# Thirteen idle matmuls taken from four places in TensorE's program and thirteen put at three others

## What was changed

The table of idle matmuls is rewritten; nothing else is. Unit 2 loses nine that stood at the claim of `dt` 1, behind the wait for `dt_ok`, and gets three ahead of that wait. Unit 3 loses one ahead of the wait of `dtp` and gets five ahead of the data wait of `pj` 0 and five ahead of the wait for `dt_ok`. Unit 5 loses two at `h112`, the last FFN one at its first `cw` tile.

```diff
-AWAKE = {('A', 0, 'T', 0): 1, ('A', 0, 'qkv', 0): 2, ('H', 0, 0, 0, 'g'): 30, ('B', 2, 'dt', 0, 1): 9,
-         ('B', 3, 'dtp', 0, 0): 1, ('B', 5, 'h112', 0, 0): 2, ('H', 1, 1, 3, 'cw'): 1}
+AWAKE = {('A', 0, 'T', 0): 1, ('A', 0, 'qkv', 0): 2, ('H', 0, 0, 0, 'g'): 30, ('B', 2, 'dt', 0, 0): 3, ('B', 3, 'pj', 0, 0): 5,
+         ('B', 3, 'dt', 0, 0): 5}
```

## The computation

```python
x = L0_attn_x
x = _layernorm(x + _L0_attn_ref(x, ...))   # qkv, running sums of exp(k)*v and exp(k), swiglu FFN of width 1024
x = _layernorm(x + _L0_ffn_ref(x, ...))    # base projection + 6 low-rank experts, top 2
x = _layernorm(x + _L1_attn_ref(x, ...))   # see below
x = _layernorm(x + _L1_ffn_ref(x, ...))    # 8 experts of width 176, top 2, and a shared one of 352

# _L1_attn_ref, the part around the change
proj = hidden_states @ in_proj_w.T                       # the tiles "pj" of the kernel
conv = silu(conv_b + sum of 4 taps of proj * conv_w)     # X
dt = softplus(einsum('blhp,hp->blh', X, dt_w) + dt_b)    # "dtp", then dt
decay = exp(dt[..., None] * -exp(A_log))                 # dt spread over the channels: the tiles "dt"
drive = dt[..., None] * Bp * X
s = decay * s + drive                                    # a scan along the sequence
y = Cp * states + Dp * X
out = (y * sigmoid(hidden_states @ gate_proj_w.T)) @ out_proj_w.T
```

## Where the time went without the edit

| | |
|---|---|
| time, median of 3 runs | 353.26 us (352.56 to 353.84) |
| profiled execution, its own time | 351.51 us |
| its span, slowest core | 349.3 us (cores: 347.8 to 349.3) |
| TensorE matmul busy | 324.2 us (93%) |
| VectorE busy | 297.1 us (85%) |
| ScalarE busy | 268.7 us (77%) |
| GpSimd busy | 136.9 us (39%) |
| granted TensorE clock, mean of a core | 0.991 to 1.000 of full speed |
| matmuls on zeros (L730) | 66 |

### Its profile

How to read it: one execution, slowest core, us unless ns; L and a number is a source line. 1 busy time by engine, 2 the same in 40 slices (tenths; PEclk the granted TensorE clock), 3 DMA queues, 4 the chain that set the end, 5 groups by cost and what they waited for, 6 DMA issues and landing times.

```text
span 349.3 us, 7060 instructions; the slowest of 8 cores (347.8 to 349.3 us)
## 1 busy us (share of the span) xinstructions
PE 324.2 (93%) x2482; PEld 227.0 (65%) x2482; DVE 297.1 (85%) x805; ACT 268.7 (77%) x519; POOL 136.9 (39%) x176
## 2 busy tenths in 40 slices
PE   8898989999999999999998987888988999999994
PEld 3665878886676565566875753565856766667871
DVE  4789988898999858869989999999988998787763
ACT  3789979999988687697488787978654898875462
POOL 2215475638331672452461242412372322325234
PEclk9899999999999999999999999999999999999998
DMA  6993046435130040030052004001011010000010
GB/s 137 280 329 135 3 121 222 135 114 189 32 92 0 2 120 1 3 60 2 3 110 40 2 0 93 1 0 32 0 28 35 9 26 0 1 2 2 2 46 17
DMA packets 24955, 21.17 MB, mean 61 GB/s; under 512 B 17832, under 2 KB 23464, under 8 KB 24408
## 3 DMA queue, kind: packets, MB, share of 16 engines
q1 hardware_dynamic: 24920, 20.72, 21.2%
HBM read 15.99 MB, written 0.52 MB: 47 GB/s over the span
## 4 chain that ended last, share of the span: by engine, by line
DVE 35%; PE 29%; ACT 16%; issue 9%; POOL 6%; DMA 3%; SPq 1%; POOLq 0%; DVEq 0%; ACTq 0%
DVE X L1549 6%; PE bank L720 6%; PE bank L713 5%; PE bank L715 5%; PE bank L714 5%; ACT L1054 4%; PE bank L725 3%; DVE kqv L1482 3%; DVE sg L1502 3%; DMA X<-in_wpack_dram 2%; DVE Wl L1417 2%; DVE drive L1594 2%; DVE bn L1319 2%; DVE kqv L1463 2%; DVE tok L1332 2%
## 5 line engine op out<-in xcount | busy, mean ns | idle before, releaser
L1716 POOL TENSOR_TENSOR hTl<-sg,hTh 128x256 f16<-128x256 f32 (+5 forms) x76 | 63.8, 841 | 122.4 <-ACT hTh L1156 122.0
L1054 ACT ACT_TABLE_LOAD x44 | 56.5, 1283 | 0.8
L713 PE MATMUL bank<-yTh,Wh 128*128 128x256 f16 (+1 forms) x180 | 55.5, 308 | 1.6 <-DVE drive L1588 1.3
L715 PE MATMUL bank<-yTh,Wl 128*128 128x256 f16 (+1 forms) x180 | 55.4, 308 | 0.0
L714 PE MATMUL bank<-yTl,Wh 128*128 128x256 f16 (+1 forms) x180 | 55.4, 308 | 0.0
L1147 ACT ACTIVATE sg<-bank 128x256 f32<-128x256 f32 (+5 forms) x76 | 32.2, 426 | 23.2 <-PE bank L715 11.8
L720 PE MATMUL bank<-Wh,hTh 128*128 128x256 f16 (+1 forms) x184 | 44.4, 273 | 2.9 <-ACT hTh L1156 2.7
L720 PE MATMUL bank<-Wl,hTh 128*128 128x256 f16 (+1 forms) x184 | 44.3, 272 | 0.0
L1549 DVE SCALAR_TENSOR_TENSOR X<-pj,sm,X 128x256 f32<-128x256 f32 (+1 forms) x72 | 42.9, 604 | 1.5 <-ACT X L1217 1.0
L1156 ACT ACTIVATE hTh<-sg 128x256 f16<-128x256 f32 (+5 forms) x76 | 34.5, 455 | 10.3 <-DVE sg L1511 5.8
L1502 DVE SCALAR_TENSOR_TENSOR sg<-bank,sg 128x256 f32<-128x256 f32 (+5 forms) x76 | 35.4, 470 | 6.1 <-ACT sg L1147 3.2
(11 more groups left out here) (207 smaller groups left out, 865.2 us busy)
## 6 DMA issues: line engine op xcount, KB each, us to landing
xa<-in_x_dram SPq DMA_DIRECT2D x8, 256.0 KB, 6.7
mine_y<-in_wpack_dram SPq DMA_DIRECT2D x2, 1024.0 KB, 9.2
pj<-in_wpack_dram SPq DMA_DIRECT2D x1, 1024.0 KB, 8.8
X<-in_wpack_dram SPq DMA_DIRECT2D x1, 1024.0 KB, 9.9
tok<-in_x_dram SPq DMA_DIRECT2D x4, 256.0 KB, 4.3
tok<-in_x_dram SPq DMA_DIRECT2D x2, 512.0 KB, 3.8
drive<-in_wpack_dram SPq DMA_DIRECT2D x1, 1014.0 KB, 12.1
pj<-in_wpack_dram SPq DMA_DIRECT2D x1, 896.0 KB, 7.6
```

Of the source, the lines that this page charges most:

```text
L713: pe.matmul(dst, lhs[0], rhs[0], start=first, stop=False, skip_group_check=True)
L715: return pe.matmul(dst, lhs[1], rhs[0], start=False, stop=last, skip_group_check=True)
L1054: act.preload_act_table_set(functions)
L1716: pool.tensor_tensor(hTl[0:m, n % HR, 0:cols], sg_of(which, u, i)[0][0:m], hTh[0:m, n % HR, 0:cols], ALU.subtract).then_inc(h_lo, 1)
```

## On the chip

Change in run time: +0.38%.

The changed kernel takes 354.23 us (median of 7 runs; without one disturbed run of 368.02 us they lie from 353.85 to 354.60) against 353.26 us before. The ratio is 1.0038, with a 95% interval of 1.0020 to 1.0055. The forecast was 352.8 us, at most 354.0.

A forecast was written before the change was run, and what follows sets the result against it. From 205 to 240 us the chain runs mostly over VectorE, so what counts is when it can begin unit 2's drive. 353.26 - 0.44 = 352.8 us, between 351.5 and 354.0.

The forecast's parts named there:

- The nine stood on the chain for 1.96 us and three come back; the dt matmuls come 1.3 us earlier.: Unit 2's dt: nine idle matmuls cost 1.96 us, three ahead of the wait about 0.65; dt matmuls about 1.3 us earlier.
- VectorE can follow by 0.44 us only, and that is the gain.: Unit 2's drive: VectorE works on other steps until 212.41 us and idles only 0.44 us before it; chain gain 0.44 us.
- The five at unit 3's pj start pj 0.6 us late, which is absorbed.: Unit 3's pj: five run after the bank wait, 1.1 us less 0.44; pj some 0.6 us later, next waits should absorb it.
- The five at unit 3's dt take 1.1 us of an idle 1.34 us and cost nothing.: Unit 3's dt: five idle matmuls take 1.1 us of TensorE's idle 1.34 us, at no cost.
- The other three removals lie in slack.: The three other idle matmuls taken away were claimed to lie in slack; no size given.
- A gain in clock from the ten of unit 3 hardly reaches the metric.: 235 to 240 us: cores 2 and 4, granted 0.69 and 0.71, ended no later than the slowest core at 1.00.
- The strongest other side, the gap before unit 3's pj grows and the clock falls there.: TensorE's gap before unit 3's pj grows from 1.3 to over 2 us, clock falls to 1.2 GHz: 354.5 us; slower 0.17.

## Review

### Why the prediction was wrong

Two instructions and one length of time are needed here. mine_y (L1604) is VectorE's small step that adds Dp * X to the scan's result for the tokens a core owns; GpSimd's product (L1704) is `q * v` on the last piece of the first attention block. The stretch is the time on one core from the first dtp matmul of unit 2 (L969) to the first one of unit 3.

**The main cause.** Removing the nine idle matmuls moved ScalarE and VectorE forward by different amounts, and that turned round the order of two instructions that had been 0.05 us apart. ScalarE's work for that piece came 0.83 us earlier, and with it GpSimd's product. VectorE's drive, scan and first mine_y of unit 2 came only 0.52 us earlier. The product now starts first, and mine_y, which reads two float32 tensors from SBUF, lasts 1.17 us instead of 0.34. That costs 0.83 us and more than eats up the 0.52 us gained; with further collisions of the same kind (the second mine_y 0.80 us, the third 0.69) it brings the stretch from 28.34 us to 29.57 on the cores that held the full clock. The evidence: with one more wait on GpSimd, which puts the product back behind mine_y, the changed kernel took 353.15 us (ratio 1.0000, interval 0.9969 to 1.0031) and the stretch 28.08 us; with VectorE made to wait for the product in the kernel before, all idle matmuls untouched, the kernel took 355.40 us (1.0074) and the stretch 30.06 us. The mean span of a core says the same: 348.8 us before (42 executions), 349.9 us with the change (6), 349.1 us with the change and the wait on GpSimd (10).

The collision also reaches the slowest cores in a second way. In the profiled execution cores 5 and 0 took longest from unit 2's dtp to the end, 149.0 and 149.1 us, where most cores took 146.3 us before. Core 5's 2.7 us are 1.2 in the stretch, 1.0 at unit 3's dt and 0.4 at a later meeting of VectorE and GpSimd that the change does not make (below). At the end of the lengthened stretch TensorE was idle for 2.09 us ahead of unit 3's dtp (0.65 before); on these two cores the granted clock then fell (0.77 and 0.76 of full speed from 229 to 236 us), TensorE reached the five idle matmuls ahead of unit 3's dt 1.3 us late, and dt started 6.44 us after dtp instead of 5.45. With the wait on GpSimd the idle time there was 0.96 us or less and no core lost the clock behind the stretch. The one idle matmul taken away at this dtp has a part in the gap that no run takes apart: with the other edits in place and the nine kept it was 0.85 to 0.88 us.

In the trace before, VectorE's drive (L1588), which takes one operand from a PSUM bank, kept its 0.75 us while the product ran beside it; mine_y and the scans, with two tensors in SBUF, did not keep theirs beside GpSimd. The Trainium skill, "SBUF — State Buffer", section "Who interferes with whom", says that a VectorE instruction with two SBUF inputs and a GpSimd instruction that reads SBUF share a read port, and that whichever issues first holds it until it ends. The trace agrees: mine_y ends within 0.15 us of the product's end (215.31 and 215.16 us).

Point by point:

- *The nine stood on the chain for 1.96 us and three come back; the dt matmuls come 1.3 us earlier.* Right: they started 7.94 us into the stretch before, 6.63 us after, 1.31 us earlier.
- *VectorE can follow by 0.44 us only, and that is the gain.* Nearly right in size (0.52 us, as the drive starts while the instruction ahead of it is still ending), and true of the drive alone. **This is the step that failed**: I took the gain at the drive as the gain of the chain. I had priced the instructions behind it at their old durations and did not look at what GpSimd would do in the same microseconds, though its timeline shows the two starts 0.05 us apart. Since VectorE was busy nearly all the time there (6.89 of 7.00 us from 213 to 220 us on core 3 before), every lengthened instruction goes straight on the chain.
- *The five at unit 3's pj start pj 0.6 us late, which is absorbed.* Right. pj came 0.49 us later in the stretch, and with the nine put back and the rest of the change in place, these five too, the stretch was 28.34 us, as before.
- *The five at unit 3's dt take 1.1 us of an idle 1.34 us and cost nothing.* Right at the full clock: on six cores dt follows dtp by 5.45 us, as before. Wrong on cores 5 and 0, which took longest: with the clock lost, TensorE reached the five only 5.26 us after dtp, they stood on the chain for 1.09 us, and dt started 0.85 and 0.89 us after its data was there (0.05 elsewhere). The idle time that was to take them up was there only as long as TensorE was on time.
- *The other three removals lie in slack.* Right with the nine kept: the kernel took 352.33 us (0.9995) with them gone. Beside the collision, the one taken away at unit 3's dtp belongs to the gap of 2.09 us behind which two cores lost the clock, and its share is open.
- *A gain in clock from the ten of unit 3 hardly reaches the metric.* Right with the nine kept (0.9995, interval 0.9971 to 1.0020, though no core lost the clock at unit 3's dt and two had before). Wrong beside the three: with three for nine alone the time was 1.0076, and six of eight cores lost clock at unit 3's dt; the whole change, with the ten and the three small removals, was at 1.0038 and two cores. So those edits together gave back about half. The reason given, that two cores with a lower clock there ended no later than the slowest, was a misreading: these two began unit 2 about 2 us ahead of it, and from unit 2's dtp to the end they took 147.5 and 147.4 us against its 146.3.
- *The strongest other side, the gap before unit 3's pj grows and the clock falls there.* It happened, the gap went from 1.31 to 2.00 us and five of eight cores were granted 0.84 in the stretch, and the 354.5 us named for it is near the measured time, which is partly luck, as it is not the main cause. The five cores with the lower clock had the *shorter* stretch (28.96 to 29.06 us against 29.56 to 29.58): the late pj delayed ScalarE's yTh, and with it GpSimd's yTl, so that the second mine_y stayed at 0.33 us. They also ended sooner, after 146.9 to 147.5 us against 148.2 to 149.1. Where the collision is absent, the clock's price is seen cleanly: with seven idle matmuls for nine and nothing else changed, the stretch was 27.90 us at 1.00 and 28.88 and 29.00 us on the two cores that lost the clock, about 1.0 us.

What stays open: how much of the 0.38% is the collision and how much the clock can't be read off one number, because each shifts the other. On the cores with the full clock the stretch grew by 1.23 us, the collisions less the gain at the drive; the mean over all eight cores from unit 2's dtp to the end rose by 1.1 us. That one core loses the clock and its neighbour doesn't, in the same program, was seen and not explained.

The timelines of core 3 after, with the clock lost, and of core 1 after further on show two other effects:

```profile
212.25 2.32 PE L730 MATMUL bank<-zero 128*128 128x512 f16 x5 [2.01 <-DVE drive L1588]
...
217.41 0.33 DVE L1604 SCALAR_TENSOR_TENSOR mine_y<-X,Dh,drive 128x128 f32<-128x128 f32 x1
217.65 1.16 POOL L1707 TENSOR_TENSOR yTl<-kqv,yTh 128x512 f16<-128x512 f32 x1 [1.62 <-ACT yTh L1127]
```

```profile
256.10 1.43 DVE L1332 TENSOR_SCALAR tok<-tok,mv,stat 128x256 f32<-128x256 f32 x2
...
256.72 0.67 POOL L1727 TENSOR_TENSOR hwl<-X,hwh 118x256 f16<-118x256 f32 x1
```

On core 3 the five idle matmuls take 2.32 us (1.26 at the full clock), and yTl follows the mine_y instead of stopping it. On core 1 two tensor_scalar, which span 0.73 us on core 3 before, span 1.43 us beside GpSimd: each ends 0.15 us after the GpSimd instruction beside it, the first after an X<-mine_y,X, the second after hwl. This meeting at 256 us is not made by the change: cores 2, 4 and 6 have it before, and four of eight cores with the change and the nine kept. It costs 0.4 us (unit 3's dtp to unit 4's, at full clock: 55.75 to 55.80 us with it, 55.30 to 55.39 without), and which cores meet it was not explained. They have one tensor input each. The same section of the Trainium skill, "Who interferes with whom" of "SBUF — State Buffer", counts tensor_scalar among the instructions that can enter a mode with both ports and then contend with GpSimd; the trace agrees with that for these two (0.73 and 1.43 us), but no run here moved them alone.

### What to carry to other kernels

Before moving work forward on one engine, put the timelines of VectorE and GpSimd beside each other over the next few microseconds. Where a VectorE instruction with two SBUF tensors and a GpSimd one start within the amount of the shift, ask which starts first afterwards; the loser pays up to the rest of the other one (0.83 us of a product of 1.27 here), and if VectorE is the loaded engine, it should be the first. If the order matters, fix it with a wait. Idle matmuls ahead of or behind a wait also place all that follows: two fewer moved everything by 0.43 us and kept the order, three ahead of the wait for the nine behind it broke it. And idle matmuls that fit a gap fit it only while TensorE is on time: five of them cost nothing at the full clock and 0.8 to 0.9 us on the two cores that had lost it. And since the slowest of eight cores decides, a chance of losing the clock on two of them (27.90 against 29.00 us here) can eat up a sure 0.43 us on all: with seven idle matmuls for nine the time was 1.0017 of that before (0.9995 to 1.0038).

### What was not expected of the hardware

- A small VectorE instruction of 0.34 us took 1.17 us beside a GpSimd instruction of 1.27 us. The profile counts the blocked time as busy and the chain calls it "issue" (1.02 us); there is no wait in the rows. The sign of it is a changed duration for the same instruction, and VectorE's busy time of 300.0 against 297.1 us, a part of which is the meeting that the change does not make.
- The block works in both directions: GpSimd's product took 1.41 us where mine_y had started 0.05 us ahead of it, 1.26 or 1.27 where the product started first or mine_y had already ended.
- A blocked VectorE instruction does not grow by the whole overlap. Three mine_y of the changed kernel (core 5) overlapped GpSimd instructions by 1.02, 0.65 and 0.55 us and grew by 0.83, 0.47 and 0.35; the scan overlapped by 0.43 us before and by 0.71 us with the wait on GpSimd and grew by 0.23 and 0.52. The overlap less 0.2 us comes near in all five, an estimate from these rows.
- Losing the clock shortened the stretch where it moved a collision away (28.96 to 29.06 against 29.58 us).
- The clock fell in some cores only, in the same program: with seven idle matmuls for nine it fell inside the stretch on two of eight, with three for nine on five, with nine on none in the two kernels that keep the old order.
